# Two graph attention layers in one launch: four wide mask tiles a head in the first layer instead of six

### What is the reference?

```python
def layer0(x, adj, W_seq, a1, a2, W_out, b_out):        # 16 heads of 32 features
    seq = (x @ W_seq).reshape(N, H, DH)
    score1 = einsum('nhd,d->hn', seq, a1); score2 = einsum('nhd,d->hn', seq, a2)
    scores = leaky_relu(score1[:, :, None] + score2[:, None, :], 0.2)
    attn = softmax(scores + (1.0 - adj)[None] * MASK_VAL, axis=-1)
    hidden = einsum('hij,jhd->ihd', attn, seq).reshape(N, D_IN)
    return elu(hidden @ W_out + b_out)
...
# layer1: 8 heads of 64 features, the same attention, elu, then a small four-layer network
x = layernorm(x + layer0(x, adj, ...))
x = layernorm(x + layer1(x, adj, ...))
```

### What does the change do?

In the first layer the wide tiles become 0, 4, 8 and 12 instead of 0, 3, 6, 9, 12 and 15, so twelve tiles are split instead of ten. VectorE compares tiles 6 and 13 instead of 4, 9 and 14, and ScalarE compares the other 14. The third normalising step moves from tile 8 to tile 9 and the first build step from tile 4 to tile 3; these two constants hold for both layers. The ring keeps its four slots.

```diff
-NORM_AT = (5, 7, 8, 10)
-THR_AT, BUILD_AT = 3, (4, 11, 14)
+NORM_AT = (5, 7, 9, 10)
+THR_AT, BUILD_AT = 3, (3, 11, 14)
...
-L0 = Layer("l0", 16, 2, (4, 9, 14), tuple(range(0, T, 3)), 4)
+L0 = Layer("l0", 16, 2, (6, 13), tuple(range(0, T, 4)), 4)
...
-                        turned = bb(lay)[:, 0:T:3, :, 1]
+                        turned = bb(lay)[:, 0:T:4, :, 1]
```

### What did one profiled run look like?

How to read it: one execution, slowest core, us unless ns; L and a number is a source line. 1 busy time by engine, 2 the same in 40 slices (tenths; PEclk the granted TensorE clock), 3 DMA queues, 4 the chain that set the end, 5 groups by cost and what they waited for, 6 DMA issues and landing times.

```text
span 1098.0 us, 32505 instructions
## 1 busy us (share of the span) xinstructions
PE 1064.1 (97%) x13096; PEld 919.5 (84%) x13096; DVE 920.5 (84%) x1834; ACT 766.9 (70%) x621; POOL 1.6 (0%) x8
## 2 busy tenths in 40 slices
PE   5979999999999999999999999999999999999996
PEld 2439999999999999999454459999999999998442
DVE  3868999999999999998796158889887998878676
ACT  1169999999999999990344269877887778763451
POOL 0000000000000000000000000000000000000000
PEclk9999999999999999999999999999999999999999
DMA  8871111111111111100421110000001000101312
GB/s 337 332 312 41 41 41 41 41 41 41 41 41 41 41 41 41 40 13 21 135 78 63 55 58 21 26 35 21 21 21 40 22 21 21 38 4 40 115 74 81
DMA packets 21125, 70.61 MB, mean 64 GB/s; under 512 B 2848, under 2 KB 3744, under 8 KB 16384
## 3 DMA queue, kind: packets, MB, share of 16 engines
q1 hardware_dynamic: 20992, 68.66, 17.1%
HBM read 60.07 MB, written 8.59 MB: 63 GB/s over the span
## 4 chain that ended last, share of the span: by engine, by line
PE 92%; DVE 4%; DMA 3%; issue 1%; ACT 0%; SPq 0%; DVEq 0%; POOL 0%
PE psum L1009 54%; PE psum L1001 12%; PE psum L972 7%; PE psum L1005 6%; PE psum L1077 4%; PE psum L1141 3%; PE psum L1118 2%; DMA arena<-adjT 2%; PE psum L1042 2%; DMA feat<-xT 1%; DVE near L619 1%; PE psum L952 1%; PE psum L1153 1%; PE psum L1147 1%; DVE wa L575 0%
## 5 line engine op out<-in xcount | busy, mean ns | idle before, releaser
L442 ACT ACTIVATE arena<-arena,thr_unit 128x1024 uint8<-128x1024 f32 (+1 forms) x464 | 672.7, 1520 | 104.9 <-PE psum L1009 81.8
L1009 PE MATMUL psum<-arena 128*128 128x100 bf16 (+1 forms) x9216 | 637.8, 225 | 3.2 <-DVE arena L673 2.5
L1009 PEld LDWEIGHTS psum<-arena 128*128 128x128 fp8e4 x9216 | 603.1, 96 | 6.3 <-issue 6.1
L691 DVE SCALAR_TENSOR_TENSOR arena<-arena,near 128x512 uint32<-128x512 uint32 (+1 forms) x512 | 276.6, 550 | 8.2 <-ACT arena L442 4.2
L1001 PE MATMUL psum<-arena 128*128 128x200 bf16 x1536 | 241.5, 250 | 6.1 <-DVE arena L673 6.1
L1005 PE MATMUL psum<-arena,near 128*128 128x100 bf16 x1536 | 228.1, 207 | 0.0
L707 DVE TENSOR_SCALAR arena<-arena 128x256 uint32<-128x256 uint32 (+1 forms) x416 | 142.0, 341 | 33.7 <-DVE arena L691 4.2
L1001 PEld LDWEIGHTS psum<-arena 128*128 128x128 fp8e4 x1536 | 147.0, 96 | 7.0 <-issue 6.8
L717 DVE TENSOR_REDUCE num<-psum 128x132 f32<-128x396 f32 (+1 forms) x256 | 130.2, 561 | 26.5 <-PE psum L1009 20.0
L1005 PEld LDWEIGHTS psum<-arena,near 128*128 128x128 fp8e4 x1536 | 146.9, 96 | 0.0
L972 PE MATMUL psum<-w_proj,feat 128*128 128x512 f32 x256 | 114.5, 603 | 11.5 <-DMA feat<-xT 11.5
(11 more groups left out here) (73 smaller groups left out, 453.4 us busy)
## 6 DMA issues: line engine op xcount, KB each, us to landing
arena<-adjT SPq DMA_DIRECT2D x16, 1024.0 KB, 10.7
arena<-rows SPq DMA_DIRECT2D x16, 1024.0 KB, 4.7
arena<-rows SPq DMA_DIRECT2D x16, 512.0 KB, 3.5
feat<-xT SPq DMA_DIRECT2D x4, 1024.0 KB, 12.1
arena<-x SPq DMA_DIRECT2D x16, 256.0 KB, 2.8
x_keep<-arena SPq DMA_DIRECT2D x16, 256.0 KB, 2.1
arena<-x_keep SPq DMA_DIRECT2D x16, 256.0 KB, 2.6
out<-arena SPq DMA_DIRECT2D x16, 256.0 KB, 2.1
```

The source lines that it names most:

```text
L442: nc.scalar.activation(firsts(lay, t).bitcast(u8), row(lay, s % 2), ACT.Identity, bias=thr_unit[:, s % 2, 0, t:t + 1], scale=BIG)\
L691: nc.vector.scalar_tensor_tensor(out=tile, in0=tile, scalar=SIGNS, in1=near(lay, s, t).bitcast(u32), op0=ALU.bitwise_xor, op1=ALU.bitwise_ ...
L1009: last = nc.tensor.matmul(bank_out(lay, it, m, m + 1), tile[:, at], src[:, m, :], start=(first and m == 0), stop=(t == T - 1), skip_group_ ...
```

### What were the times without the change?

| engine, line | what | count | busy us | mean ns |
|---|---|---|---|---|
| TensorE | matmuls, all | 13096 | 1064.1 (97% of the span) | |
| TensorE L1009 | split tiles | 9216 | 637.8 | 225 |
| TensorE L1001, L1005 | wide tiles | 1536 each | 241.5, 228.1 | 250, 207 |
| VectorE | all | 1834 | 920.5 (84%) | |
| VectorE L691 | masks | 512 | 276.6 | 550 |
| VectorE L707 | second masks | 416 | 142.0 | 341 |
| VectorE L678 | compares | 48 | 61.3 | 1277 |
| VectorE L717 | drains of a bank | 256 | 130.2 | 561 |
| ScalarE L442 | compares | 464 | 672.7 | 1520 |

### What was expected?

It took TensorE and VectorE at almost the same pace in the first layer, VectorE setting it. A head: 27.37 - 0.4 + 2.1 = 29.1 us; fifteen heads +27, less about 1.4; 1098.7 + 25.3 = 1124 us, range 1114 to 1131.

### Did it help?

The kernel now needs 3.1% more time.

The changed kernel takes 1132.99 us (median of 5, 1132.96 to 1134.04), against 1098.85 us for the kernel before on the same chip: a ratio of 1.031, interval 1.0297 to 1.0322. It is slower, by 34.1 us. The forecast of 1124 us had the direction and the mechanism, and was too small: the time lies above its range.

A forecast was written before the change was run, and what follows sets the result against it.

The forecast's parts named there:

- Where the two engines stood before: First layer, kernel before: TensorE needs 27.1 us a head against a measured 27.31; VectorE by then sets its own pace.
- Fourteen compares: ScalarE in the first layer: 14 compares at 1.90 us each are 26.7 us a head and still fit.
- The second layer: Second layer: bound by TensorE, so it should not notice the change.
- The wait: VectorE at tile 2's half, first layer: waits about 2 us for all eight banks, ahead of the drains; entered as 2.1.
- VectorE's own work: VectorE, first layer: one compare less, two second halves and one 0.15 us wait more; 0.3 us less, 0.4 in the sum.
- The number of heads and the ends: First layer: fifteen heads at 1.8 us more give +27 us; first head and last block give back about 1.4 us.

### Why the forecast had the cause right and the size wrong

The cause, as the runs show it. In the changed kernel the ring of four slots for second masks turns with twelve split tiles a head instead of ten, so the second mask of tile 2 takes the slot of tile 13 of the head before, which is free only when all eight banks of that head are ready; and VectorE has this second mask ahead of the eight drains. VectorE then stands still for 2.2 to 2.6 us in each head, the drains no longer overlap TensorE's last block, and a head takes 29.77 us instead of 27.31. The forecast named this wait as the cause. Putting this one wait into the otherwise unchanged kernel before made it 49.7 us slower (1150.91 against 1101.26 us). Making the one second mask behind the drains, with the rest of the change left in, brought the changed kernel from 34.1 us slower to level (1100.29 against 1101.26). Moving the wide tiles to 0, 5, 10 and 15, so that the slot comes from tile 12, left 3.3 us of loss.

Point by point:

- **Where the two engines stood before.** The forecast took TensorE at 27.1 us a head of its own and VectorE as the engine that by then sets the pace. The traces bear it out: in the changed kernel with the second mask of tile 2 made behind the drains, TensorE is 16.5 us of 320 less busy than in the kernel before, VectorE waits for TensorE nowhere between 120 and 440 us, a head still takes 27.4 us, and the kernel's time stays.
- **ScalarE.** Fourteen compares, 26.7 us a head, were said to fit. They do: it idles 3.05 us a head in the changed kernel, and with one compare given back to VectorE the kernel was 15 us slower still over its reference, not faster.
- **The second layer.** It was said not to notice its moved pieces. Its start moved by 33.0 us and the end by 33.1.
- **The wait: right mechanism, too short.** This is the step that failed. The forecast put the end of TensorE's last block 4.3 us after the second mask ("half") of tile 15 and VectorE at the half of tile 2 after 2.4 us, and entered 2.1 us for the wait, though 4.3 - 2.4 is 1.9. The 2.4 us held: the half of tile 15 ends at 281.21 and VectorE is done with what stands before the half of tile 2 at 283.58, 2.37 us later. The other side is 286.17 - 281.21 = 4.96 us and not 4.3: 0.15 until TensorE starts, 4.48 of block, 0.33 until VectorE starts. The forecast had taken the block at the spacing of its matmuls, 3 x 1.43 us, and left out that the last of them has to finish, and both handovers between engines. The stall is 2.59 us in place of 2.1. In every second head it is only 2.2 us, behind a pause of VectorE of about 0.3 us, but the head is as long: from the end of that stall to the end of the next half of tile 15 VectorE needs 24.81 us, and 24.81 + 4.96 = 29.77.
- **VectorE's own work: too much taken off.** The forecast let it fall by 0.4 us a head in the final sum, having worked out 0.3 just before. Without the stall a head that has no pause takes 29.77 - 2.59 = 27.18 us in the changed kernel, against 27.37 in the later heads of the kernel before: it fell by 0.2. One more compare gone is 1.20 us from start to start, two halves more are 0.68, and most of the rest went to halves that stand directly behind their own mask and wait 0.15 us: three a head before, now four and the one that stalls. These two terms, 0.5 us for the stall and 0.2 us for the work, make the 0.7 by which 29.77 exceeds the forecast's 29.1.
- **The number of heads and the ends.** Fifteen heads at 1.8 us less 1.4 us were forecast (25.6 us, of which 25.3 went into the sum). The extra time falls in fourteen: 14 x (29.77 - 27.30) = 34.6 us. From the last block of the fifteenth head to that of the sixteenth it is 546.85 - 519.41 = 27.44 us, about as before; VectorE has no values to build in the last head, and TensorE sets the pace there. The first head starts its last block 1.2 us earlier (102.65 against 103.87), and what follows the last block of the last head starts 0.35 us sooner behind it. So the sum is 34.6 - 1.2 - 0.35 = 33.0 us, and the span grew by 33.1. Fifteen heads for fourteen was a small error beside the 0.7 us a head, which over fourteen heads is 10 us: about the 9 us between 1124 and 1133.

The Trainium skill, in TensorE: Matmul & The Clock Gate, Single matmul latency, gives the time of one warm bf16 matmul of N columns as (398 + N) / 2.4 ns; for 100 columns that is an estimate of 207.5 ns. The trace agrees: the matmuls of the last block (bf16 columns against fp8 weights) take 205 to 208 ns each, though they start 45 ns apart. As the profile models the ends of matmuls, this is not a second measurement; what is measured is the 4.96 us from VectorE to VectorE. The part of the block that the forecast left out shows in the chain too: 96 matmuls that feed more matmuls take 4.31 us, and the same number ahead of a wait 4.49 to 4.50.

### What carries over to other kernels?

When the number of uses of a ring changes, work out again which earlier use each slot falls on, and what event frees it: here one slot slid from a tile that is free early to one that is free only at the head's end. A wait in the stream of an in-order engine is paid by all that stands behind it, so what has to wait longest belongs behind work that is already ready; moving one instruction behind eight drains was worth all of the 34 us. And time that leaves one engine is worth nothing while another keeps the same pace: price each engine's round before and after, with the finishing time of the last matmul and both handovers in it.

### What did the runs show of the hardware that was not expected?

Handing over from VectorE to TensorE took 0.15 us (281.21 to 281.36), and from TensorE's last matmul, whose end the profile models, to VectorE 0.33 us (285.84 to 286.17); a head that passes both in each round pays 0.48 us for them. A VectorE instruction that waits for the one just before it starts 0.15 us after that has ended, where independent ones start about 0.08 us before the end (masks of 0.68 us are 0.60 us apart), so each such pair costs 0.23 us more than a pair with another instruction between. With the wide tiles at 0, 5, 10 and 15 there were seven such pairs a head where the kernel before had three: 4 x 0.23 = 0.9 us more, which outweighs the 0.5 us by which one compare less and two second masks more shorten VectorE's work, and makes heads of 27.80 us out of 27.37.
